# Six small VectorE steps behind another unit, and one pair of GpSimd subtractions inside the loop

## The chip, the cores and the metric

The kernel runs on the eight cores of one Trainium2 chip. Every core computes 256 of the 2048 rows of the output and reads everything it needs from memory itself; the cores don't talk to each other. The time is the device time of the slowest core in microseconds. It was measured in three runs; besides, one execution was taken by the profiler, and the rows below are from that one.

## The reference, cut to what matters

The model is one layer of a Macaron block on z of 2048 x 128: half a feed-forward step, attention with 16 heads of width 64 over all 2048 rows, half a feed-forward step.

```python
x = x + 0.5 * ffn(layernorm(x))          # silu(x Wg^T) * (x Wu^T), then Wd^T; hidden width 384
n = layernorm(x)
q, k, v = (n @ w @ fc + b for w, fc, b in ...)      # each of 16 heads x 64
attn = softmax(q k^T / 8)                # per head, over 2048 keys
x = x + (attn v) @ fco_w + fco_b
x = x + 0.5 * ffn(layernorm(x))
```

## The kernel before, in words

**Blocks and steps.** A core has 256 queries and 16 heads. Two heads with their 256 queries form a block of 512 columns, so there are eight blocks. A block goes over the 2048 keys in eight steps of 256 keys (two tiles of 128), so the big loop has 64 steps. For each step `t` TensorE computes the scores (`scores(t)`, lines 1227 and 1228, two matmuls for each of two tiles: one with the queries QQ and keys, and one with the rounding remainder QL of the queries and two more rows that hold a shift), ScalarE takes their exponential twice (`probabilities(t)`: Ph in 16 bits on line 696, the full one into `work`, which is Pf, on line 706), GpSimd forms what the 16-bit copy lacks (`remainder(t)`, line 539, into Pl), and TensorE multiplies both parts by the values (`products_hi` on line 1272, `products_lo_and_sums` on lines 1296 and 1299).

**The shift.** The exponentials need the largest score of each query. So before a block begins, its scores are computed once more in rough form: 16 units per block, each a matmul of 512 keys by 128 queries (lines 1042 and, for two half-depth ones side by side, 1050), and a maximum by VectorE (line 827, into pm). Units are found well ahead: those of block 1 up to unit 9 before the loop, the rest in the loop's first double cycle, (1,10) to (1,15) and then (2,0), (2,1), (2,2). When all 16 units of a block are there, six small VectorE reductions of 128 x 4 values, `shift_stage(g, 0)` to `(g, 5)`, turn the maxima into the shift (lines 787 to 806). Each waits for the one before. The last one counts up `shift_ready`; SyncE then moves the result in four copies of 1 KB into two rows of QL (`move_shifts`, line 463), and the first scores of the block wait for them (`shift_written`, line 1217). Block 0's shift goes another way, before the loop.

**Where the stages stand.** `unit_job(unit)` on VectorE takes the maximum of a unit and then the stages that `shift_stages_at(unit)` lists: two behind each of the next block's units 0, 1 and 2. The units themselves alternate between two PSUM banks: a unit's matmul waits until the maximum two units before it has been taken (`job_free`).

**Order.** Every engine's order is written out by hand. Before the loop there are lists of steps (`TENSOR_BEFORE`, `SCALAR_BEFORE`, `VECTOR_BEFORE`, `POOL_BEFORE`). In the loop TensorE goes by double cycles of four steps: scores of four steps (`t` to `t + 3`), between them the unit matmuls in named slots and the high products of steps `t - 2` to `t + 1`, and at the end the low products of these four steps. Double cycle 1 begins with `scores(2)`, double cycle 3 with `scores(6)`, so `scores(8)`, block 1's first, is the third of double cycle 3. In double cycle 1 units (1,15) and (2,0) are the slot "fourth product", two halves side by side, and (2,1) and (2,2) the slot "remainders" behind the low products of steps 0 to 3. Six steps of Ph and Pl are kept (`RING`), two of Pf and of the scores' banks.

**The queries' remainder.** QL's first 64 rows are the difference between the queries and their rounded form, one pair of subtractions per block (lines 571 and 573, 64 x 256 each), on GpSimd for blocks 2 to 7. `POOL_BEFORE` ends with "scores 0", "scores 1" (the remainders of steps 0 and 1) and "qp 7", the pair of the last block, whose scores begin with step 56. The loop over the other remainders (line 584) comes after that.

Of the kernel before, what the change touches and what calls it, by code (L numbers as in the profile page):

```python
# [15 lines left out]
F32 = mybir.dt.float32  # L16
# [3 lines left out]
ALU = mybir.AluOpType  # L20
# [6 lines left out]
HEADS, DK = 16, 64  # L27
# [22 lines left out]
UNITS = TPB * NTB  # L50
# [15 lines left out]
SHIFT_STAGES = 6  # L66
# [6 lines left out]
def each(*steps):  # L73

    return [(text.split()[0], int(text.split()[1])) for text in steps]


def maxima(block, first, last):
# [32 lines left out]
    *maxima(1, 3, 7), *maxima(1, 7, 8), *maxima(1, 9, 10), *maxima(1, 8, 9))  # L111
POOL_BEFORE = each(
    "ln0 0", "ln0 1", "ln0 2", "ln0 3", "HP0 3", "HP0 4", "HP0 5", "HP0 6", "ln1 0", "HP0 7", "HP0 8", "ln1 1",
    "ln1 2", "ln1 3", "bv_fo 0", "qp 2", "xb 0", "qp 3", "qp 4", "qp 6", "qp 5", "scores 0", "scores 1", "qp 7")
AFTER = each("ln2 0", "norm2 0", "T2 0", "rewarm 0", "H2 0", "H2 1", "H2 2", "D2 0")


# [28 lines left out]


VECTOR_QUERIES = [step for step in VECTOR_BEFORE if step[0] == "qp"]
HANDED_ON = [step for step in POOL_BEFORE if step[0] == "qp"]
VECTOR_NORMS = [step for step in VECTOR_BEFORE + AFTER if step[0] in ("norm0", "norm1", "norm2")]  # L150
SCALAR_NORMS = [step for step in SCALAR_BEFORE if step[0] in ("norm0", "norm1")]
FACTORS = [step for step in POOL_BEFORE + AFTER if step[0] in ("ln0", "ln1", "ln2")]
# [15 lines left out]

def shift_stages_at(unit):

    block, n = divmod(UNITS * unit[0] + unit[1] - UNITS, UNITS)
    stages = range(STAGES_PER_UNIT * n, min(STAGES_PER_UNIT * (n + 1), SHIFT_STAGES))
    return [(block, stage) for stage in stages] if block >= 1 else []


SINGLE = CYCLES - 1
# [54 lines left out]
def build(nc, z, wq, wk, wv, fcq_w, fcq_b, fck_w, fck_b, fcv_w, fcv_b, fco_w, fco_b, w_gate, w_up, w_down,  # L231
          out):
    ctx = ExitStack()
    with ctx:
# [76 lines left out]
        QQ = sb("QQ", [P, BLOCKS * QB], F32R)  # L311
        QL = sb("QL", [P, BLOCKS * QB], F32R)
# [35 lines left out]
        handed_used = sem("handed_used")  # L348
# [17 lines left out]
        block = ctx.enter_context(nc.Block())  # L366

        def wait_emptied(engine, what, i):
            bank, use = bank_and_use(what, i)
            engine.wait_ge(gen_free[bank], use)  # L370
# [20 lines left out]
        def handed_buffer(what, i):  # L391
            return handed[:, HANDED_ON.index((what, i)) % HANDED_RING, :]

        def half(a):
            return slice(DK * a, DK * (a + 1))

        def queries_of(g, a):
            return slice(QB * g + OWN * a, QB * g + OWN * (a + 1))
# [85 lines left out]
        @block.gpsimd  # L484
        def _(pool):
            def fill(ins, n):
                ins.then_inc(const_ready, 1)
                pool.wait_ge(const_ready, n)

            fill(nc.gpsimd.memset(ident[:, :], 0.0), 1)  # L490
            fill(nc.gpsimd.affine_select(out=ident[:, :], in_=ident[:, :], compare_op=ALU.not_equal, fill=1.0,  # L491
                                         base=0, pattern=[[-1, P]], channel_multiplier=1), 2)
            fill(nc.gpsimd.memset(minus_half[:, :], -0.5), 3)
            fill(nc.gpsimd.memset(K1[DK:SCORE_ROWS, :].bitcast(F32), 1.0), 4)
            fill(nc.gpsimd.memset(ones[:, :], 1.0), 5)
            fill(nc.gpsimd.memset(ones16[:, :], 1.0), 6)
            fill(nc.gpsimd.memset(fkT[:, :, :], 0.0), 7)
            links = [0]

            def link(ins):  # L500

                links[0] += 1
                ins.then_inc(pool_chain, 1)
                pool.wait_ge(pool_chain, links[0])

            def norm_factors(what, i):

                tiles = tiles_of(what, i)
                own = slice(tiles[0], tiles[-1] + 1)
                needs_offset = ("norm" + what[-1], i) in SCALAR_NORMS  # L510

                pool.wait_ge(stats_ready, NORMS.index((what, i)) + 1)
                if needs_offset:
                    nc.gpsimd.tensor_scalar(minus_mean[:, own], meanvar[:, own, 0], -1.0, None, ALU.mult)
                link(nc.gpsimd.tensor_scalar(var_eps[:, own], meanvar[:, own, 1], EPS, None, ALU.add))
                power = nc.gpsimd.tensor_tensor(rstd[:, own], var_eps[:, own], minus_half[:, 0:len(tiles)], ALU.pow)
                if needs_offset:
                    link(power)
                    power = nc.gpsimd.tensor_tensor(offset[:, own], minus_mean[:, own], rstd[:, own], ALU.mult)
                power.then_inc(factors_ready, 1)  # L520

            def hidden_lo(i):

                k = SPLIT_STEPS.index(("H0", i))
                b, c = divmod(i, HC)
                pool.wait_ge(h_hi_ready, k + 1)
                if b >= 2:

                    wait_filled(pool, "D0", b - 2)
                nc.gpsimd.tensor_tensor(h_parts[:, 1, b % 2, c, :], h_raw[:, k % H_RING, :], h_parts[:, 0, b % 2, c, :],  # L530
                                        ALU.subtract).then_inc(h_lo_ready, 1)

            def remainder(t):

                pool.wait_ge(exp_done, t + 1)
                if t >= RING:
                    pool.wait_ge(product_done, t + 1 - RING)
                part = slice(0, QB if t in SHARED else KPS * QB)
                nc.gpsimd.tensor_tensor(Pl[:, t % RING, part], Pf[:, t % 2, part], Ph[:, t % RING, part],  # L539
                                        ALU.subtract).then_inc(lo_ready, 1)  # L540

            for what, i in POOL_BEFORE:
                if what == "scores":
                    remainder(i)
                elif what in ("ln0", "ln1"):
                    norm_factors(what, i)
                elif what == "HP0":
                    hidden_lo(i)
                elif what == "bv_fo":

                    wait_emptied(pool, "biases", 0)
                    pool.wait_ge(fc_in["fo"], 16 * 2)
                    link(nc.gpsimd.tensor_tensor(bv_products, fo[:, :, :], bv[:, :].unsqueeze(2).to_broadcast(
                        [P, PAIRS, EMBED]), ALU.mult))
                    n = PAIRS // 2
                    while n > 1:
                        link(nc.gpsimd.tensor_tensor(bv_products[:, 0:n, :], bv_products[:, 0:n, :],
                                                     bv_products[:, n:2 * n, :], ALU.add))
                        n //= 2
                    nc.gpsimd.tensor_tensor(bv_products[:, 0, :], bv_products[:, 0, :], bv_products[:, 1, :],  # L560
                                            ALU.add).then_inc(bv_fo_ready, 1)
                elif what in ("norm0", "norm1"):
                    pool.wait_ge(factors_ready, FACTORS.index(("ln" + what[-1], i)) + 1)
                    for t in tiles_of(what, i):
                        last = nc.gpsimd.tensor_scalar(XN[:, t, :], X[:, t, :], meanvar[:, t, 0:1], rstd[:, t:t + 1],
                                                       ALU.subtract, ALU.mult)
                    last.then_inc(pool_xn_ready, 1)
                elif what == "qp":

                    wait_emptied(pool, what, i)  # L570
                    link(nc.gpsimd.tensor_tensor(QL[0:DK, queries_of(i, 0)], handed_buffer(what, i)[half(0), :],
                                                 QQ[half(0), queries_of(i, 0)].bitcast(F32), ALU.subtract))
                    nc.gpsimd.tensor_tensor(QL[0:DK, queries_of(i, 1)], handed_buffer(what, i)[half(1), :],
                                            QQ[half(1), queries_of(i, 1)].bitcast(F32), ALU.subtract
                                            ).then_inc(handed_used, 1)

                    pool.wait_ge(handed_used, HANDED_ON.index((what, i)) + 1)
                elif what == "xb":
                    wait_emptied(pool, "bout", 0)
                    wait_emptied(pool, "T1", 0)  # L580
                    for t in range(OWN_TILES):
                        nc.gpsimd.tensor_tensor(X[:, t, :], X[:, t, :], bout[:, :], ALU.add).then_inc(x_biased, 1)

            for t in range(EARLY, STEPS - 1):
                remainder(t)
            norm_factors("ln2", 0)

        @block.scalar
        def _(act):
# [14 lines left out]
            def around(what, i):  # L604
# [58 lines left out]
                elif what == "qp":  # L663
# [3 lines left out]
                    last.then_inc(hi_ready, 1)  # L667
                    if (what, i) in HANDED_ON:
                        n = HANDED_ON.index((what, i))
                        if n >= HANDED_RING:  # L670
# [730 lines left out]
```

## Time and profile before

| what | value |
|---|---|
| median of three runs | 240.04 us (239.58 to 240.41) |
| the profiled execution | 239.07 us |
| its slowest core, span | 236.8 us (cores 234.3 to 236.8) |
| granted TensorE clock by core, 0 to 7 | 0.993, 0.992, 0.993, 0.993, 1.000, 0.993, 0.993, 0.991 |
| busy: TensorE, VectorE, ScalarE, GpSimd | 95%, 66%, 74%, 70% |

The span runs from a core's first instruction to its last; the device time has 2.3 us around it. All times in rows are microseconds from the start of the span unless they are marked as ns. Engines are PE (TensorE matmul), PEld (its weight load), DVE (VectorE), ACT (ScalarE), POOL (GpSimd) and SP (SyncE; SPq are its DMA issues). Matmuls are pipelined: they start 0.2 to 0.25 us apart where 0.4 us is shown for one. The granted clock is the share of full speed that the chip let TensorE have.

### The profile page before, as it was taken

The page shows a single profiled execution, that of the slowest core. Times are in us where ns is not written, and L with a number is a line of the kernel's source. Part 1 is how long each engine was busy: PE and PEld are TensorE (multiplying, and loading weights), DVE is VectorE, ACT ScalarE, POOL GpSimd, SP SyncE. Part 2 cuts the span into 40 slices and gives each one's busy share as a digit, 9 for nine tenths or more (in the row PEclk, how much of TensorE's full clock was granted, in tenths as well). Part 3 has the DMA queues.
Part 4 walks back from the last instruction along what each step waited for, and adds up shares of the span by engine and source line. Part 5 has one row for each costly group of instructions (what it writes and reads, how often), then busy time and mean ns, then how long its engine had stood idle before and what let it go on. Part 6 is the DMA issues. An engine that isn't in the chain of part 4 may idle for free.

```text
span 236.6 us, 4369 instructions; the slowest of 8 cores (234.3 to 236.8 us)
## 1 busy us (share of the span) xinstructions
PE 225.9 (95%) x1538; PEld 147.6 (62%) x1538; DVE 155.3 (66%) x373; ACT 175.4 (74%) x252; POOL 164.5 (70%) x128
## 2 busy tenths in 40 slices
PE   7899999999998699999999999999999999999975
PEld 7879878677664446565664755656565464555574
DVE  2598876998684538766864875766676477444452
ACT  3488989877895578597957959768795887989301
POOL 6326852817799956968969878896986986967010
PEclk9999999999999889999999999999999999999999
DMA  5960003253100000000000000000000000000000
GB/s 154 236 133 4 1 3 67 61 122 78 36 0 0 1 3 1 0 1 4 1 1 3 1 1 4 0 0 5 0 1 4 0 1 3 0 4 3 0 0 22
DMA packets 15239, 5.66 MB, mean 24 GB/s; under 512 B 9241, under 2 KB 14514, under 8 KB 15218
## 3 DMA queue, kind: packets, MB, share of 16 engines
q1 hardware_dynamic: 14274, 4.79, 10.3%
q10 hardware_dynamic: 944, 0.59, 1.0%
q8 instruction: 12, 0.20, 0.4%
q14 instruction: 9, 0.07, 0.1%
HBM read 3.09 MB, written 0.13 MB: 14 GB/s over the span
## 4 chain that ended last, share of the span: by engine, by line
PE 85%; POOL 5%; ACT 3%; DVE 2%; issue 2%; DMA 1%; SPq 1%; POOLq 0%; ACTq 0%
PE banks L1227 13%; PE banks L1296 12%; PE banks L1228 11%; PE banks L1272 10%; PE banks L1042 7%; PE banks L1035 5%; PE banks L1050 5%; PE banks L1306 4%; POOL Pl L539 4%; PE banks L1115 3%; PE banks L1014 3%; PE banks L1256 3%; PE banks L1139 2%; PE banks L1151 2%; PE banks L1167 1%
## 5 line engine op out<-in xcount | busy, mean ns | idle before, releaser
L539 POOL TENSOR_TENSOR Pl<-work,Ph 128x1024 f16<-128x1024 f32 (+1 forms) x63 | 126.4, 2027 | 26.9 <-ACT work L706 26.5
L827 DVE TENSOR_REDUCE pm<-banks 128x1 f32<-128x512 f32 x128 | 85.0, 688 | 42.4 <-PE banks L1050 25.8
L696 ACT ACTIVATE Ph<-banks 128x1024 f16<-128x1024 f32 x64 | 66.4, 1037 | 28.1 <-PE banks L1228 28.0
L706 ACT ACTIVATE work<-banks 128x1024 f32<-128x1024 f32 x63 | 65.7, 1043 | 1.6 <-POOL Pl L539 1.6
L1227 PE MATMUL banks<-QQ,KK 128*128 128x512 f32 x128 | 55.5, 434 | 3.0 <-DMA QL<-shift_parts 1.9
L1228 PE MATMUL banks<-QL,K 66*128 66x512 f32 x128 | 51.5, 402 | 0.0
L1272 PE MATMUL banks<-Ph,TT 128*128 128x512 f16 x128 | 38.5, 388 | 0.0
L1042 PE MATMUL banks<-KK,QQ 128*128 128x512 f32 x80 | 36.9, 479 | 0.0
L1227 PEld LDWEIGHTS banks<-QQ,KK 128*128 128x128 f32 x128 | 24.6, 192 | 15.1 <-issue 5.7
L1296 PE MATMUL banks<-Pl,TT 128*32 128x512 f16 x256 | 31.2, 381 | 0.7 <-POOL Pl L539 0.7
L1299 PE MATMUL banks<-Pl,ones 128*32 128x512 f16 x128 | 31.1, 381 | 0.0
L1299 PE MATMUL banks<-Ph,ones 128*32 128x512 f16 x128 | 31.1, 381 | 0.0
L1228 PEld LDWEIGHTS banks<-QL,K 66*128 66x128 f32 x128 | 24.6, 192 | 4.3
L1296 PEld LDWEIGHTS banks<-Pl,TT 128*32 128x32 f16 x256 | 11.1, 96 | 16.2 <-issue 5.0
L1042 PEld LDWEIGHTS banks<-KK,QQ 128*128 128x128 f32 x80 | 15.6, 197 | 7.9 <-issue 1.6
L1272 PEld LDWEIGHTS banks<-Ph,TT 128*128 128x128 f16 x128 | 7.8, 99 | 17.2 <-issue 14.2
L1306 PE MATMUL banks<-ident 128*128 128x128 f32 x90 | 14.0, 315 | 1.5 <-POOL ident L491 1.5
L947 DVE TENSOR_TENSOR Pl<-work,Ph 128x512 f16<-128x512 f32 x11 | 9.8, 894 | 8.7 <-ACT work L706 7.5
L1306 PEld LDWEIGHTS banks<-ident 128*128 128x128 f32 x90 | 13.0, 228 | 2.0 <-POOL ident L491 1.5
L1050 PE MATMUL banks<-KK,QQ 64*128 64x512 f32 x24 | 12.2, 508 | 0.0
L1050 PE MATMUL banks<-XTL,QQ 64*128 64x512 f32 x24 | 12.1, 503 | 0.0
L908 DVE SCALAR_TENSOR_TENSOR X<-banks,rsum,X 128x128 f32<-128x128 f32 x32 | 9.8, 347 | 2.3 <-PE banks L1256 1.8
(146 smaller groups left out, 308.4 us busy)
## 6 DMA issues: line engine op xcount, KB each, us to landing
X<-in_z SPq DMA_DIRECT2D x4, 256.0 KB, 7.2
QQ<-QQ SPq DMA_DIRECT2D x16, 64.0 KB, 2.1
fo_u<-in_fco_w SPq DMA_DIRECT2D x1, 512.0 KB
K<-KK SPq DMA_DIRECT2D x4, 128.0 KB, 2.2
XTL<-KK SPq DMA_DIRECT2D x4, 128.0 KB, 2.3
QL<-shift_parts SPq DMA_DIRECT2D x28, 1.0 KB, 2.0
moved_sums<-fo_u SPq DMA_DIRECT2D x28, 1.0 KB, 2.0
fq<-in_fcq_w SPq DMA_DIRECT2D x1, 256.0 KB, 4.3
```

The costliest lines, as they stand in the source:

```text
L539: nc.gpsimd.tensor_tensor(Pl[:, t % RING, part], Pf[:, t % 2, part], Ph[:, t % RING, part], ALU.subtract).then_inc(lo_ready, 1)
L696: nc.scalar.activation(Ph[:, t % RING, :].rearrange("p (k q) -> p k q", k=KPS), scores, ACT.Exp)
L706: nc.scalar.activation(Pf[:, t % 2, :].rearrange("p (k q) -> p k q", k=KPS), scores, ACT.Exp).then_inc(exp_done, 1)
L827: return nc.vector.reduce_max(pm[:, block_ % 2, tile, chunk:chunk + 1], full, AXX)
L1042: return nc.tensor.matmul(full, every(QQ, QB * block_ + first_of(tile)), KK[:, tokens(chunk)], start=True, stop=True)
L1050: return nc.tensor.matmul(full, every(QQ, QB * block_ + first_of(tile))[half(a), :], keys[half(a), tokens(chunk)], start=True, stop=True)
L1227: nc.tensor.matmul(S[t % 2][:, k, :], KK[:, keys], QQ[:, tokens(g)], start=True, stop=False)
L1228: last = nc.tensor.matmul(S[t % 2][:, k, :], K1[0:SCORE_ROWS, keys], QL[0:SCORE_ROWS, tokens(g)], start=False, stop=True)
L1272: nc.tensor.matmul(UB, TT[:, KPS * js + k, :, :].rearrange("p a d -> p (a d)"), Ph[:, s % RING, QB * k:QB * (k + 1)], start=js == 0 and k ...
L1296: nc.tensor.matmul(UB[rows, :], TT[:, KPS * js + k, 0, rows], lo, start=False, stop=final, skip_group_check=True)
L1299: last = nc.tensor.matmul(SUMB[32 * n:32 * (n + 1), :], ones16[:, :], part, start=first, stop=final)
L1306: nc.tensor.matmul(bank[:, 0:P], ident[:, :], ident[:, :], start=True, stop=True)
```

## The change

The six stages of block 1 run behind the maximum of its own last unit, (1,15), instead of behind (2,0), (2,1) and (2,2); later blocks keep their places. The pair of subtractions "qp 7" leaves the end of `POOL_BEFORE` and stands in GpSimd's loop ahead of `remainder(11)`. Its place in `HANDED_ON`, the order in which the pairs are counted, stays the last.

```diff
-    "ln1 2", "ln1 3", "bv_fo 0", "qp 2", "xb 0", "qp 3", "qp 4", "qp 6", "qp 5", "scores 0", "scores 1", "qp 7")
+    "ln1 2", "ln1 3", "bv_fo 0", "qp 2", "xb 0", "qp 3", "qp 4", "qp 6", "qp 5", "scores 0", "scores 1")
...
-HANDED_ON = [step for step in POOL_BEFORE if step[0] == "qp"]
+LATE_QUERIES, LATE_STEP = ("qp", 7), 11
+HANDED_ON = [step for step in POOL_BEFORE if step[0] == "qp"] + [LATE_QUERIES]
...
 def shift_stages_at(unit):
 
+    if unit == (1, UNITS - 1):
+        return [(1, stage) for stage in range(SHIFT_STAGES)]
     block, n = divmod(UNITS * unit[0] + unit[1] - UNITS, UNITS)
     stages = range(STAGES_PER_UNIT * n, min(STAGES_PER_UNIT * (n + 1), SHIFT_STAGES))
-    return [(block, stage) for stage in stages] if block >= 1 else []
+    return [(block, stage) for stage in stages] if block >= 2 else []
...
+            def left_of_queries(what, i):
+
+                wait_emptied(pool, what, i)
+                link(nc.gpsimd.tensor_tensor(QL[0:DK, queries_of(i, 0)], handed_buffer(what, i)[half(0), :],
+                                             QQ[half(0), queries_of(i, 0)].bitcast(F32), ALU.subtract))
+                nc.gpsimd.tensor_tensor(QL[0:DK, queries_of(i, 1)], handed_buffer(what, i)[half(1), :],
+                                        QQ[half(1), queries_of(i, 1)].bitcast(F32), ALU.subtract
+                                        ).then_inc(handed_used, 1)
+
+                pool.wait_ge(handed_used, HANDED_ON.index((what, i)) + 1)
...
             for t in range(EARLY, STEPS - 1):
+                if t == LATE_STEP:
+                    left_of_queries(*LATE_QUERIES)
                 remainder(t)
```

## Rows read from the trace of the kernel before

**Rows 1.** Spans and mean granted clock of two of the cores.
```profile
core 4: 234.3 us, clock 1.000
...
core 6: 236.8 us, clock 0.993
```
**Rows 2.** TensorE's waits, core 6: total us, times, longest.
```profile
PE banks L1227 <- DMA QL<-shift_parts: 1.8, 1, 1.8
...
PE banks L1296 <- POOL Pl L539: 0.7, 1, 0.7
```
**Rows 3.** Chain of waits of core 6: start us, us, what.
```profile
77.55 0.17 DVE shift_parts L787
...
79.58 1.99 DMA QL<-shift_parts
```
**Rows 4.** TensorE in order of time, core 6: start, us, instruction, [idle before].
```profile
74.81 0.40 PE L1296 MATMUL banks<-Pl,TT 128*32 128x512 f16 x2 [0.74 <-POOL Pl L539]
...
75.35 0.51 PE L1050 MATMUL banks<-KK,QQ 64*128 64x512 f32 x1
...
79.20 0.57 PE L1042 MATMUL banks<-KK,QQ 128*128 128x512 f32 x1
81.62 0.50 PE L1227 MATMUL banks<-QQ,KK 128*128 128x512 f32 x1 [1.84 <-DMA QL<-shift_parts]
...
89.12 0.51 PE L1227 MATMUL banks<-QQ,KK 128*128 128x512 f32 x1
```
**Rows 5.** Two stretches of core 6: engines' busy us, then clock, DMA, GB/s.
```profile
72.10:75.80 3.70, 2.96 (x38) 1.07 (x37) 1.53 (x4) 2.95 (x3) 3.70 (x3) 1.00 0.00 0
...
81.60:85.90 4.30, 4.28 (x12) 2.56 (x13) 0.69 (x1) 1.94 (x2) 2.40 (x2) 0.60 0.00 0
```
**Rows 6.** TensorE in order of time, core 4.
```profile
80.67 0.50 PE L1227 MATMUL banks<-QQ,KK 128*128 128x512 f32 x1 [1.84 <-DMA QL<-shift_parts]
...
86.62 0.51 PE L1227 MATMUL banks<-QQ,KK 128*128 128x512 f32 x1
...
96.44 0.38 PE L1296 MATMUL banks<-Pl,TT 128*32 128x512 f16 x2
```
**Rows 7.** VectorE in order of time, core 6.
```profile
57.62 0.17 DVE L792 TENSOR_REDUCE tops<-pm 128x4 f32<-128x16 f32 x1
...
58.60 0.16 DVE L787 TENSOR_REDUCE shift_parts<-shift 128x4 f32<-128x8 f32 x1
...
72.70 1.29 DVE L827 TENSOR_REDUCE pm<-banks 128x1 f32<-128x512 f32 x2 [1.58 <-PE banks L1050]
...
75.90 0.69 DVE L827 TENSOR_REDUCE pm<-banks 128x1 f32<-128x512 f32 x1 [1.64 <-PE banks L1050]
```
**Rows 8.** GpSimd in order of time, core 6.
```profile
68.90 0.73 POOL L571 TENSOR_TENSOR QL<-handed,QQ 64x256 fp32r<-64x256 f32 x1
...
70.52 12.76 POOL L539 TENSOR_TENSOR Pl<-work,Ph 128x1024 f16<-128x1024 f32 x6
```
**Rows 9.** ScalarE in order of time, core 6.
```profile
69.01 1.04 ACT L706 ACTIVATE work<-banks 128x1024 f32<-128x1024 f32 x1
...
77.96 1.02 ACT L706 ACTIVATE work<-banks 128x1024 f32<-128x1024 f32 x1
```
**Rows 10.** GpSimd in order of time, core 4.
```profile
83.94 4.24 POOL L539 TENSOR_TENSOR Pl<-work,Ph 128x1024 f16<-128x1024 f32 x2 [1.59 <-ACT work L706]
89.88 8.48 POOL L539 TENSOR_TENSOR Pl<-work,Ph 128x1024 f16<-128x1024 f32 x4 [1.69 <-ACT work L706]
100.68 8.45 POOL L539 TENSOR_TENSOR Pl<-work,Ph 128x1024 f16<-128x1024 f32 x4 [2.31 <-ACT work L706]
```
**Rows 11.** The transfers out of shift_parts, core 6, whole span.
```profile
DMA to landing us min/median/max: 1.9/2.0/3.9
```
**Rows 12.** GpSimd's remainders by shape, core 6: busy us, mean ns, idle before.
```profile
L539 POOL TENSOR_TENSOR Pl<-work,Ph 128x1024 f16<-128x1024 f32 x52 | 109.9, 2141 | 21.3 <-ACT work L706 21.1
L539 POOL TENSOR_TENSOR Pl<-work,Ph 128x512 f16<-128x512 f32 x11 | 16.5, 1504 | 5.5 <-ACT work L706 5.5
```

More of the change, by code:

```diff
@@ L568, in _ @@
                 elif what == "qp":
[L570 to L577, printed above, removed]
+                    left_of_queries(what, i)
                 elif what == "xb":
```

## The prediction

> **What bounds the kernel now.** I read the views in this order. First the spans and clocks of the cores: seven of eight show a granted TensorE clock just under 1 (core 6's row stands for them), core 4 shows 1.000 and is the shortest by about 2 us [rows 1]. Then TensorE's waits over the whole span of the slowest core, core 6: the longest one behind a transfer happens once, 1.8 us, for the copy of the shift rows into QL; only one wait on GpSimd is left, 0.7 us [rows 2]. Inside the big loop TensorE waits for almost nothing else, so the loop is TensorE's own work, and whatever holds TensorE once moves the end by as much.
>
> Then the chain of waits around that stall: the sixth shift stage of block 1 ends at 77.72 (77.55 + 0.17), SyncE issues its four copies one after the other, the last transfer starts at 79.58 and lands at 81.57 [rows 3]. TensorE's timeline there: its last maxima matmul ends at 79.77 (79.20 + 0.57), the first score matmul of step 8 starts at 81.62 after 1.84 us of nothing, and step 10 starts at 89.12 [rows 4]. The reader should see one thing more. The granted clock is 1.00 in the stretch before the stall and 0.60 on the mean in the 4.3 us after it [rows 5], so most of these 4.3 us ran at the lower of the two levels, 1.2 of 2.4 GHz. From step 8 to step 10 core 6 takes 89.12 - 81.62 = 7.50 us; core 4, with the same wait but an undisturbed clock, takes 86.62 - 80.67 = 5.95 us [rows 4, 6]. The stall thus costs 1.84 us itself and 1.55 us behind it.
>
> **Does a gain there reach the end?** From step 10 to the end core 6 takes 236.8 - 89.12 = 147.68 us and core 4 takes 234.3 - 86.62 = 147.68 us [rows 1, 4, 6]. Core 4 came there 2.5 us earlier and kept all of it. So I pass the whole gain on.
>
> **The six stages: what moves.** Nothing is added or removed: six small VectorE reductions change place, and four 1 KB transfers follow. Before, two stages stood behind each of units (2,0), (2,1), (2,2); after, all six stand behind (1,15). VectorE takes (1,15) and (2,0) from 72.70, in 1.29 us together [rows 7]. One maxima reduction is 0.69 us when alone, so (1,15) ends at about 73.39. The stages of block 0, which already run as one chain, show the price: first start 57.62, sixth start 58.60, so (58.60 - 57.62) / 5 = 0.196 us from one to the next, and 0.16 us for the last [rows 7]. With the 0.03 us that lie between two stages (0.196 less 0.16) as handover the chain begins at 73.42 and ends at 73.42 + 5 x 0.196 + 0.16 = 74.56, against 77.72. Issues and landing move with it by 3.16 us: the rows land at 81.57 - 3.16 = 78.41. SyncE has nothing else to issue in between (its next transfers are the sums of block 0, which come after the products of step 7). TensorE arrives for step 8 at about 79.7, so the wait goes with 1.3 us to spare. First part of the sum: -1.84.
>
> **What the chain delays.** Behind the chain on VectorE stands the maxima reduction of (2,0), and for that waits the matmul of unit (2,2), because the two job banks alternate. (2,0) starts at 73.42 + 6 x 0.196 = 74.60 and ends at 75.29; TensorE sees it at about 75.33. If the matmul-fed reduction slips in right behind the last stage's start it is some 0.14 earlier, 75.2. Before, TensorE was at (2,1) and (2,2) at 75.35 [rows 4]. So the new wait stands exactly where TensorE stands now, and the pair costs nothing: I take 75.30, a gain of 0.05, with ends of 0 and 0.15. The far bound on the gain's side is the 0.74 us below, were (2,2) not held at all; on the loss's side 0.3 us, were the first stage to start that much later than I set it.
>
> **The queries' remainder leaves the front.** The pair of subtractions sits on GpSimd from 68.90 until remainder 2 starts at 70.52: 1.62 us [rows 8]. Without it remainder 2 starts at 68.90 and remainder 3 at 68.90 + 2.13 = 71.03 (six take 12.76, 2.13 each [rows 8]); its exponentials are there at 69.01 + 1.04 = 70.05 [rows 9]. It is done at 73.16 instead of 74.78, so TensorE's 0.74 us wait for it at 74.81 goes [rows 2, 4], and TensorE issues the half of (2,1) at 75.35 - 0.74 = 74.61. There it meets the wait for (2,0) worked out above and stands still from some 74.6 plus a half tile to 75.3. One wait takes the place of the other; this edit is cover for the chain and worth almost nothing by itself.
>
> **The queries' remainder inside the loop.** Same 1.62 us, now ahead of remainder 11. Core 4 is the model for this stretch, as its clock is whole. GpSimd stands idle for 1.69 us and then does remainders 10 to 13 in 8.48 us, 2.12 each, from 89.88 [rows 10]. With the pair in: remainder 10 ends at 92.00, the pair at 93.62, remainder 11 at 95.74. TensorE's first matmul on it is at 96.44 [rows 6]: 0.70 us to spare. Remainder 13 ends at 99.98, and 14 cannot start before 100.68 [rows 10], so GpSimd has caught up by then. ScalarE's second exponential of step 13 waits for remainder 11 until 95.74 and ends near 96.8; its two of step 14 end where remainder 14 starts, so they begin near 98.6 and are not touched. GpSimd enters this stretch later relative to TensorE than on core 4: remainder 6 still has to wait for its exponentials, done at 77.96 + 1.02 = 78.98 [rows 9], and two remainders of 2.13 end at 83.24, 3.52 after step 8 starts at 79.72, where core 4's remainder 8 started 3.27 after it (83.94 - 80.67) [rows 6, 10]. That is 0.25 of the 1.69 idle, so the cost is nothing. Without that cover it would be up to 1.62.
>
> **What is late next.** Step 8 also needs the exponentials of step 6, at 78.98: 0.74 us before 79.72. No new stall there.
>
> **Sum.** -1.84 (wait) - 1.55 (clock behind it) - 0.05 (units) + 0 (GpSimd) = -3.44 us. The profiled execution took 239.07 us, so 235.6 for one like it; the span of core 6 goes to about 233.4. The median of the runs shown is 240.04, 0.97 above the profiled execution, and the forecast of the median is 240.04 - 3.44 = 236.6 us.
>
> **A rule that speaks against it.** The clock is whole in the stretch with the 0.74 us gap (the row is core 6's; the other seven read the same 1.00), and fell after the 1.84 us gap on seven of eight, so a gap of about 0.7 us at (2,2) should leave it whole [rows 1, 5]. The Trainium skill, "TensorE: Matmul & The Clock Gate", section "A second HAM failure mode: psum-queue depth-cycling", says that short idle moments between groups of matmuls can also make the clock fall and rise, and its Part 1 that the chip's view of activity runs free of the kernel, so that one kernel comes out differently from run to run. Core 4 beside the others agrees with the second; no row of before shows the first. By it the second term of the sum could be lost.
>
> **Rivals.**
> - The clock falls elsewhere: the new gap at (2,2), or one near it, takes it instead. For it: the fall is no fixed thing, core 4 had the same stall without it. Against: the 0.74 us gap in the same place left 1.00 [rows 5]. One core of eight is enough, as the slowest counts. Gain 1.84 + 0.05 = 1.89: 238.15 us.
> - The rows land late: the transfers of this line take 1.9 to 3.9 us to land, 2.0 mostly [rows 11]. At 3.9 they land 1.9 later, at 80.3, and TensorE waits 0.6: 237.2 us.
> - It does not do what it says: the stages behind (1,15) are held by something I don't see and land as before. Then only the 0.74 at remainder 3 is won: 239.3 us.
> - Swallowed: GpSimd or ScalarE sets the pace of the loop and the end stays, 240 us. For it: remainders fill 8.48 us of the 10.80 from 89.88 to 100.68 [rows 10]. Against: the 147.68 twice, above.
> - Slower: the pair in the loop holds remainder 11 beyond 96.44, TensorE stops there and the clock falls in that place. Then 1.89 of gain is left to lose, and it decides at a stop of 1.89 us, a pair of 1.62 + 0.70 + 1.89 = 4.2 us, 2.6 times its length. To be 0.72 us slower than before takes 4.9 us: 240.8 us. The worst stretching that rows show on GpSimd is the half-width remainder, 1504 ns where half of a whole one is 1071, 1.4 times [rows 12]; the pair would then be 2.27 us and stay inside the 0.70.
>
> **How the numbers follow.** Forecast 0.70; clock 0.12; late landing 0.05; not done 0.02; swallowed 0.06; slower 0.05. Below about 0.7 us (0.3%) no change can be told. Faster is the first four, 0.89; same 0.06; slower 0.05. The range: on the low side the forecast with the whole 0.74 won (235.9) and half a microsecond for the spread of the runs (239.58 to 240.41); on the high side the clock's rival with its spread: 235.3 to 238.4.
>
> **What would show it.** Right: no wait of TensorE on QL at step 8; SyncE's first issue for block 1 near 74.6; clock 1.00 on all cores through the loop; steps 8 to 10 in 5.95 us; a wait of TensorE for VectorE of some 0.7 us at (2,2), and none on GpSimd at remainder 3 or 11; 147.7 us from step 10 to the end. Wrong: a clock below 0.995 on the slowest core, a wait on GpSimd near remainder 11, or a tail longer than 147.7.

## The result and the profile after

The changed kernel takes 236.63 us, the median of four runs (236.08 to 238.22), against 240.1 us for the kernel before (239.58 to 240.41): ratio 0.987, 95% interval 0.983 to 0.991. A second set of six runs, beside runs of the kernel before on the same chip (median 239.33), gave 0.986 (0.984 to 0.988). The forecast was 236.6 us. Two runs further on, one of the kernel before (265.29) and one of the stages behind (2,0) (263.67), had several cores at a granted clock down to 0.82 and stand in no median and no ratio here.

The profiled execution took 236.91 us. Spans and clocks of two of its cores:

```profile
core 4: 232.2 us, clock 1.000
...
core 6: 234.8 us, clock 0.998
```

Core 4, which had kept its clock before [rows 1], is 2.1 us shorter. Core 6 is still the longest, for two reasons that lie outside the changed stretch. In this execution it waits 2.0 us for weights at the start, as the first of these lines of TensorE's waits on it shows (total, times, longest); before, the same line has 0.6. And its copy of the output ends 3.4 us after VectorE's last instruction, where it was 2.3. So the comparisons below use a stretch that neither end touches: from TensorE's matmul of unit (1,15) to the start of VectorE's last instruction ahead of the output copy. On core 6 before it began here:

```profile
72.15 0.51 PE L1050 MATMUL banks<-KK,QQ 64*128 64x512 f32 x1
```

The waits after the change:

```profile
PE banks L1022 <- ACT w_f L633: 2.0, 2, 1.4
...
PE banks L1235 <- ACT work L714: 0.5, 2, 0.3
PE banks L1058 <- DVE pm L835: 0.3, 1, 0.3
```

The list answers [rows 2]: neither the wait on QL nor the one on GpSimd at remainder 3 is in it. A small one on VectorE is new, at the half-depth unit matmuls (line 1058 is 1050 of before).

The timeline of TensorE on core 6, where it answers [rows 4] (1235 was 1227, 1304 was 1296; the order is start, us, instruction, idle time before it):

```profile
72.83 0.51 PE L1058 MATMUL banks<-KK,QQ 64*128 64x512 f32 x1
...
75.11 0.51 PE L1058 MATMUL banks<-KK,QQ 64*128 64x512 f32 x1
75.90 0.50 PE L1058 MATMUL banks<-XTL,QQ 64*128 64x512 f32 x1 [0.28 <-DVE pm L835]
76.33 0.51 PE L1235 MATMUL banks<-QQ,KK 128*128 128x512 f32 x1
...
79.71 0.58 PE L1050 MATMUL banks<-KK,QQ 128*128 128x512 f32 x1
80.12 0.39 PE L1235 MATMUL banks<-QQ,KK 128*128 128x512 f32 x1
80.35 0.40 PE L1236 MATMUL banks<-QL,K 66*128 66x512 f32 x1
...
85.93 0.51 PE L1235 MATMUL banks<-QQ,KK 128*128 128x512 f32 x1
...
95.74 0.38 PE L1304 MATMUL banks<-Pl,TT 128*32 128x512 f16 x2
```

Read it as five stations: unit (1,15) at 72.83, the pair (2,1) and (2,2) at 75.11 and 75.90 (no longer side by side), step 6 at 76.33, step 8 at 80.12 and step 10 at 85.93. Steps 8 to 10 take 5.81 us, and step 8 has no wait of its own. The granted clock in the two stretches that answer [rows 5] is 1.00 in both:

```profile
72.80:76.30 3.50, 3.22 (x37) 1.34 (x36) 2.72 (x9) 1.93 (x2) 3.50 (x3) 1.00 0.00 0
80.10:84.40 4.30, 4.30 (x32) 2.38 (x34) 2.25 (x5) 4.30 (x6) 4.30 (x3) 1.00 0.00 0
```

VectorE and SyncE on core 6. The maximum of (1,15), the first and the sixth stage, the maximum of (2,0) directly behind (with two more in its line), and SyncE's four issues, after (line 466) and before (line 463):

```profile
73.37 0.69 DVE L835 TENSOR_REDUCE pm<-banks 128x1 f32<-128x512 f32 x1 [1.59 <-PE banks L1058]
74.10 0.17 DVE L800 TENSOR_REDUCE tops<-pm 128x4 f32<-128x16 f32 x1
...
75.08 0.16 DVE L795 TENSOR_REDUCE shift_parts<-shift 128x4 f32<-128x8 f32 x1
75.16 1.97 DVE L835 TENSOR_REDUCE pm<-banks 128x1 f32<-128x512 f32 x3
```
```profile
75.27 2.45 SPq L466 DMA_DIRECT2D QL<-shift_parts  x4
```
```profile
77.74 2.45 SPq L463 DMA_DIRECT2D QL<-shift_parts  x4
```

The six stages take 75.24 - 74.10 = 1.14 us, and the first issue follows 2.4 us after (1,15) reached TensorE, where it was 5.6 before (77.74 - 72.15).

GpSimd on core 6 around the moved pair:

```profile
89.19 2.14 POOL L542 TENSOR_TENSOR Pl<-work,Ph 128x1024 f16<-128x1024 f32 x1 [1.15 <-ACT work L714]
91.30 0.72 POOL L548 TENSOR_TENSOR QL<-handed,QQ 64x256 fp32r<-64x256 f32 x1
92.09 0.73 POOL L550 TENSOR_TENSOR QL<-handed,QQ 64x256 fp32r<-64x256 f32 x1
92.90 6.34 POOL L542 TENSOR_TENSOR Pl<-work,Ph 128x1024 f16<-128x1024 f32 x3
99.98 2.15 POOL L542 TENSOR_TENSOR Pl<-work,Ph 128x1024 f16<-128x1024 f32 x1 [0.74 <-ACT work L714]
```

Remainder 11 begins at 92.90 and ends 2.11 later, at 95.01. TensorE uses it at 95.74, so 0.73 us of cover are left, and by remainder 14 GpSimd waits again.

Over all cores the stretch from (1,15) to the last instruction was 161.60 to 161.95 us on the seven cores whose clock fell (median 161.66) and 160.35 on core 4. Now it is 157.81 to 158.17 on all eight (median 158.07). The medians differ by 3.59 us on the seven; core 4 gained 2.30. In parts, with the range over the seven cores before and over all eight after:

| from | before, us | core 4 before | after, us |
|---|---|---|---|
| (1,15) to step 6 | 3.59 to 3.65 | 3.65 | 3.49 to 3.51 |
| step 6 to step 8 | 5.79 to 5.83 | 5.81 | 3.79 to 3.83 |
| step 8 to step 10 | 7.48 to 7.50 | 5.95 | 5.80 to 5.81 |
| step 10 to the last instruction | 144.67 to 145.04 | 144.94 | 144.71 to 145.07 |

By step 10 the seven cores had gained 3.79 to 3.88 us (median 3.83). Some of that is lost behind step 10 on cores 1, 2, 3 and 5: the copies of a later block's shift land there some 5 us after their first issue, and TensorE's weight load waits 0.27 to 0.47 us for them. This is core 1:

```profile
159.10 0.19 PEld L1235 LDWEIGHTS banks<-QQ,KK 128*128 128x128 f32 x1 [0.45 <-DMA QL<-shift_parts]
```

The filled stall below, which leaves every stage in its old place, shows such waits on four cores too (0.21 to 0.50), so they occur without the change as well; in the profile of before only core 3 has one (0.2).

### The profile page after: what moved, and what is told of

It reads as the page before. It is cut to its first block, busy times and chain, and to the rows that moved or that the text cites. A ratio compares the mean times of both kernels' runs of the same rounds, so it can differ in the third digit from the quotient of the medians.

```text
span 234.8 us, 4368 instructions; the slowest of 8 cores (232.2 to 234.8 us)
## 1 busy us (share of the span) xinstructions
PE 224.0 (95%) x1538; PEld 146.4 (62%) x1538; DVE 155.6 (66%) x373; ACT 175.2 (75%) x252; POOL 164.5 (70%) x128
## 4 chain that ended last, share of the span: by engine, by line
PE 88%; DMA 3%; DVE 3%; ACT 2%; issue 2%; POOLq 0%; ACTq 0%; POOL 0%
PE banks L1235 14%; PE banks L1236 12%; PE banks L1304 12%; PE banks L1280 11%; PE banks L1050 9%; PE banks L1043 5%; PE banks L1058 5%; PE banks L1123 3%; DMA w_int<-in_w_up 3%; PE banks L1022 3%; PE banks L1264 3%; PE banks L1147 2%; PE banks L1159 2%; PE banks L1175 1%; PE banks L1314 1%
## 5 line engine op out<-in xcount | busy, mean ns | idle before, releaser
L1235 PE MATMUL banks<-QQ,KK 128*128 128x512 f32 x128 | 54.7, 428 | 1.2 <-DVE QL L900 0.6
L1236 PE MATMUL banks<-QL,K 66*128 66x512 f32 x128 | 50.8, 397 | 0.0
L1280 PE MATMUL banks<-Ph,TT 128*128 128x512 f16 x128 | 38.0, 384 | 0.0
L1314 PE MATMUL banks<-ident 128*128 128x128 f32 x90 | 13.4, 306 | 1.5 <-POOL ident L494 1.5
L1314 PEld LDWEIGHTS banks<-ident 128*128 128x128 f32 x90 | 12.4, 219 | 2.0 <-POOL ident L494 1.5
L518 POOL TENSOR_SCALAR var_eps<-meanvar 128x4 f32<-128x4 f32 (+1 forms) x9 | 2.0, 226 | 13.2 <-DVE meanvar L761 12.8
```

Source lines behind the costliest of these rows:

```text
L1235: nc.tensor.matmul(S[t % 2][:, k, :], KK[:, keys], QQ[:, tokens(g)], start=True, stop=False)
L1236: last = nc.tensor.matmul(S[t % 2][:, k, :], K1[0:SCORE_ROWS, keys], QL[0:SCORE_ROWS, tokens(g)], start=False, stop=True)
L1280: nc.tensor.matmul(UB, TT[:, KPS * js + k, :, :].rearrange("p a d -> p (a d)"), Ph[:, s % RING, QB * k:QB * (k + 1)], start=js == 0 and k ...
L1314: nc.tensor.matmul(bank[:, 0:P], ident[:, :], ident[:, :], start=True, stop=True)
```

## The experiments

The first four ran on one chip and the last four on another. "Stretch" is the one above, median of the eight cores or of the cores named; ratios are to the kernel before on the same chip, whose median was 239.6 us beside the first four and 239.3 beside the last four.

| kernel | median us | ratio, 95% interval | stretch us |
|---|---|---|---|
| before (the profiled execution above) | 240.1 | 1 | seven cores 161.66; core 4 160.35 |
| changed | 236.63 | 0.987, 0.983 to 0.991 | 158.07 |
| stages only | 235.77 | 0.983, 0.980 to 0.986 | 158.1 |
| pair only | 238.40 | 0.994, 0.993 to 0.996 | five cores 159.2; three 160.9 |
| stall filled | 237.69 | 0.991, 0.989 to 0.994 | 160.3 |
| stages behind (2,0) | 235.4 | 0.981, 0.978 to 0.984 | 157.6 |
| pair three times | 240.87 | 1.007, 1.004 to 1.010 | six cores 163.7; two 162.0 |
| pair twice | 236.67 | 0.989, 0.986 to 0.991 | 159.1 |
| two queues | 236.02 | 0.986, 0.984 to 0.988 | 157.4 |
| changed, again | 236.28 | 0.986, 0.984 to 0.988 | 158.0 |

**The stages alone.** The kernel before, with the new `shift_stages_at`; "qp 7" stays in `POOL_BEFORE`.

```diff
+    if unit == (1, UNITS - 1):
+        return [(1, stage) for stage in range(SHIFT_STAGES)]
...
-    return [(block, stage) for stage in stages] if block >= 1 else []
+    return [(block, stage) for stage in stages] if block >= 2 else []
```

> Only the six stages of block 1 move; the GpSimd pair 'qp 7' stays at the front. My theory (the stages carry the whole gain, the pair is cover only for a wait that is replaced): TensorE keeps its 0.7 us wait for remainder 3, arrives at units (2,1) and (2,2) when the maximum of (2,0) is just taken, and from there all is as in the changed kernel. From unit (1,15) to the last output step 158.1 to 158.4 us against 161.65 before; median about 236.7, ratio 0.986. Rival (the pair brings its own 0.74 us): 0.74 us slower than the changed kernel, near 237.4, ratio 0.989.

Measured: a stretch of 157.9 to 158.3 us, the same as the changed kernel within 0.1; the rival's 0.74 is not there. TensorE and VectorE in order of time on that run's slowest core show why:

```profile
74.74 0.39 PE L1298 MATMUL banks<-Pl,TT 128*32 128x512 f16 x2 [0.71 <-POOL Pl L541]
...
75.29 0.51 PE L1052 MATMUL banks<-KK,QQ 64*128 64x512 f32 x1
75.29 0.50 PE L1052 MATMUL banks<-XTL,QQ 64*128 64x512 f32 x1
```
```profile
74.45 0.68 DVE L829 TENSOR_REDUCE pm<-banks 128x1 f32<-128x512 f32 x1
```

The wait for remainder 3 is there, and behind it (2,1) and (2,2) start side by side without a wait. By then (2,0) has been taken: its maximum starts at 74.45 and lasts 0.68. The stages carry the gain; with the stages where the change puts them, the pair's move brings 0.1 us up to step 6 (3.50 us from (1,15) instead of 3.60 to 3.65), of which the whole stretch shows no more than 0.06.

**The pair alone.** The changed kernel, with the stages where they were.

```diff
-    if unit == (1, UNITS - 1):
-        return [(1, stage) for stage in range(SHIFT_STAGES)]
...
-    return [(block, stage) for stage in stages] if block >= 2 else []
+    return [(block, stage) for stage in stages] if block >= 1 else []
```

> Only the pair 'qp 7' moves into the loop; the stages stay behind (2,0), (2,1), (2,2). My theory: TensorE's 0.74 us wait at remainder 3 goes, units (2,1) and (2,2), the stages, the landing and step 8 all come 0.74 us earlier, the 1.84 us wait and the slow clock behind it stay: 160.9 from unit (1,15) to the last output step, median about 239.4, ratio 0.997. Rival (the wait on QL is not driven by these units): the wait grows to 2.6 us and the time stays, ratio 1.000. Rival (the pair costs time in the loop): TensorE waits for GpSimd at remainder 11, ratio above 1.000.

Measured: the wait is as long as before. TensorE's wait on its slowest core, core 4, and the granted clock behind the stall on core 4 and on core 0:

```profile
PE banks L1233 <- DMA QL<-shift_parts: 1.8, 1, 1.8
```
```profile
80.70:85.00 4.30, 4.30 (x12) 2.47 (x13) 0.69 (x1) 1.96 (x3) 2.38 (x2) 0.60 0.00 0
```
```profile
80.70:85.00 4.30, 4.30 (x31) 2.29 (x34) 1.43 (x3) 3.26 (x4) 2.67 (x2) 1.00 0.00 0
```

Step 6 and step 8 come 0.9 us sooner on all cores, where 0.74 was expected, and the wait of 1.80 to 1.87 us ahead of step 8 stays: 160.8 to 161.2 us on the three cores whose clock fell, as expected, and 159.1 to 159.5 on the five where it held. Why the clock held on five cores here and on one in the profile of before is not shown; whether it does differs from run to run of one kernel. The median, 238.4, came lower than the 239.4 expected. The cores that held don't explain it, since the slowest core counts and had a fallen clock in nine of the ten runs; 0.2 us is what the wait at remainder 3 was worth beyond 0.74, 0.5 that the kernel before was faster beside this run (239.6 instead of 240.1), and the rest is open. Behind step 10 the loop pays nothing for the pair (144.67 to 145.09 us).

**The stall filled.** The kernel before, with seven matmuls ahead of step 8 whose results are overwritten by it.

```diff
                         wait_emptied(pe, "nm", 0)
                     else:
+                        if g == 1:
+                            pe.wait_ge(exp_done, t - 1)
+                            keep_warm(gate_banks[0], 7)
                         pe.wait_ge(shift_written, SHIFT_MOVES * g)
```

> The kernel before with seven matmuls of 128 columns, whose results nobody reads, put into the wait ahead of step 8 (0.22 us each, 1.6 of the 1.84 us). Nothing else moves, the shift rows land as late as before. My theory (the slow clock is the price of the idle time): the granted clock stays 1.00 on all cores, step 8 starts where it did, steps 8 to 10 take 5.95 instead of 7.50 us, and 1.3 to 1.55 us are won: median about 238.6, ratio 0.994. Rival (the slow clock has another cause, such as the work ahead of the stall or eight cores at once): the clock still falls to 0.6 behind step 8 and the time stays, ratio 1.000.

Measured: TensorE on its slowest core is busy with the seven through the gap, and step 8 starts at 81.85 with 0.27 us of wait left (each of the seven shows as two records). The clock in 1.6 us of the gap and in the 4.3 us behind it, columns as in the stretches above:

```profile
79.86 1.72 PE L1309 MATMUL banks<-ident 128*128 128x128 f32 x14
81.85 0.51 PE L1230 MATMUL banks<-QQ,KK 128*128 128x512 f32 x1 [0.27 <-DMA QL<-shift_parts]
```
```profile
79.60:81.20 1.60, 1.60 (x15) 1.56 (x15) 1.15 (x2) 1.47 (x2) 1.60 (x1) 1.00 0.14 2
81.20:85.50 4.30, 4.03 (x19) 2.24 (x17) 0.69 (x1) 2.39 (x3) 2.73 (x3) 1.00 0.02 4
```

All eight cores keep 0.999 or 1.000 and the stretch is 160.1 to 160.6 us: as on core 4 of the kernel before. Nothing but TensorE's idleness was changed, so the idle time is what brought the clock down. Steps 8 to 10 take 5.92 to 5.95 us instead of 7.48 to 7.50: the fall was worth 1.55 us there, as expected, and 161.66 - 160.27, about 1.4, over the whole stretch.

**The stages one unit later.** The changed kernel with the stages behind the maximum of (2,0).

```diff
-    if unit == (1, UNITS - 1):
+    if unit == (2, 0):
         return [(1, stage) for stage in range(SHIFT_STAGES)]
```

> The changed kernel, but the six stages stand behind the maximum of (2,0) instead of (1,15). My theory (the new wait of (2,2) for the maximum of (2,0) costs 0.78 us that the pair's departure had freed): the wait at (2,2) goes, TensorE is 0.78 us earlier at step 6; the stages end 0.6 us later, the rows land near 79.6 on the profiled core where step 8 is reached near 79.35, so 0.25 us of wait come back and the clock stays whole. Net 0.4 to 0.5 us faster than the changed kernel, 157.6 from unit (1,15) to the last output step, median about 236.2, ratio 0.984. Rival (the wait at (2,2) costs nothing, something else holds step 6): same as the changed kernel or slower by the later landing, 236.6 to 236.9.

Measured: 157.4 to 157.7, 0.5 us less than the changed kernel, as expected. The pair of units runs side by side again, and the rows land just when TensorE comes for them. TensorE, and then the chain, of its slowest core:

```profile
74.58 0.50 PE L1058 MATMUL banks<-XTL,QQ 64*128 64x512 f32 x1
75.02 0.51 PE L1235 MATMUL banks<-QQ,KK 128*128 128x512 f32 x1
```
```profile
77.03 1.99 DMA QL<-shift_parts
79.01 0.04 issue
79.06 0.51 PE banks L1235
```

Step 8 starts 4.04 us after step 6 here, against 3.79 in the changed kernel: of the 0.78 us freed at (2,2), 0.25 go to the landing, and steps 8 to 10 take 5.91 to 5.95 us where the changed kernel takes 5.80. The wait at (2,2) is therefore a real cost of the place chosen for the stages.

**The pair three times.** The changed kernel; ahead of `remainder(11)` the two subtractions are done three times, each with the same result.

```diff
                 if t == LATE_STEP:
+                    for _ in range(2):
+                        left_again(*LATE_QUERIES)
                     left_of_queries(*LATE_QUERIES)
```

> The changed kernel, but the pair 'qp 7' ahead of remainder 11 is done three times over with the same result, 4.86 instead of 1.62 us on GpSimd: the slower rival of the prediction, made to happen. My theory (0.73 us of cover, then TensorE stops): remainder 11 ends 3.24 us later, TensorE stops 2.5 us for GpSimd at the low product of step 11, refilling takes 0.2 us, and the clock falls behind that stop on some cores at least: from unit (1,15) to the last output step 160.8 us where the clock stays whole and 162.1 where it falls, against 158.05 for the changed kernel and 161.65 for the one before; ratio 0.996 to 1.004. Rival (remainders have more slack, the loop catches up): less than 159.

Measured: slower than before, 240.87 us. Its TensorE stops for GpSimd, and the clock of the next stretches on the same core (core 6) is as low as 0.50; the last lines are two of its cores.

```profile
98.33 0.39 PE L1313 MATMUL banks<-Pl,TT 128*32 128x512 f16 x2 [2.34 <-POOL Pl L542]
```
```profile
96.00:100.00 4.00, 1.67 (x12) 0.91 (x13) 0.83 (x4) 1.03 (x1) 3.92 (x3) 0.92 0.08 1
100.00:104.00 4.00, 4.00 (x11) 2.71 (x10) 1.42 (x4) 2.38 (x3) 3.04 (x3) 0.50 0.00 0
104.00:108.00 4.00, 4.00 (x14) 2.32 (x13) 2.40 (x4) 2.07 (x3) 3.71 (x2) 0.73 0.00 0
```
```profile
core 3: 237.0 us, clock 0.993
...
core 6: 239.4 us, clock 0.985
```

The stop is 2.33 to 2.38 us on the eight cores, close to the 2.5 worked out, and nothing is caught up later. Two cores lose 4.0 us in all (162.0), as expected; on the other six the clock stays down longer (0.985 or 0.986 over the span instead of 0.993) and they lose 5.4 to 5.8. That second size was not expected; it is taken up below.

**The pair twice.** The same with one repetition.

> The same with the pair done twice, 3.24 us. My theory: TensorE stops 0.9 us at the low product of step 11 (1.62 less 0.73 of cover), plus up to 0.2 for refilling; the clock stays whole, as it did with gaps of 0.7 and 0.8 us: 159.0 to 159.2 from unit (1,15) to the last output step, ratio 0.988 to 0.990. Rival (a stop here brings the clock down whatever its length): 160.4. Rival (full cover): 158.05 as without it.

Measured: 158.75 to 159.6, median 159.1. TensorE's stop on the slowest core:

```profile
96.74 0.39 PE L1313 MATMUL banks<-Pl,TT 128*32 128x512 f16 x2 [0.75 <-POOL Pl L542]
```

The clock is 0.999 or 1.000 on all cores. So the cover is about the 0.73 us read from the trace, a stop of 0.75 (0.73 to 0.79 over the cores) costs about 1.0 with what surrounds it, and it left the clock alone here.

**Two queues for the copies.** The variant with the stages behind (2,0); ScalarE issues two of block 1's four copies.

```diff
-                for part in range(2):
+                for part in range(1 if g == 1 else 2):
...
                     probabilities(2 * cycle + 1)
+                if cycle == 2:
+                    act.wait_ge(shift_ready, 2)
+                    for a in range(2):
+                        act.dma_start(QL[DK + 1:DK + 2, queries_of(1, a)].bitcast(F32),
+                                      shift_parts[:, 1, OWN_TILES * a:OWN_TILES * (a + 1)]
+                                      ).then_inc(shift_written, 16)
```

> The stages behind (2,0) as before in this study, and two of the four copies of block 1's shift rows are issued by ScalarE, which is idle then, instead of SyncE. My theory (in the variant with the stages behind (2,0) the rows land 0.2 us after TensorE could have begun step 8): they land about 1.2 us sooner, step 8 follows the last maxima matmul without a gap, 0.24 us are won: 157.3 from unit (1,15) to the last output step against 157.57. Rival (ScalarE's issues delay its exponentials of step 6, which step 8 needs): a wait for ScalarE of some 0.3 us takes its place, 157.6 or more.

> The changed kernel unaltered, beside the others on the same chip: 158.05 from unit (1,15) to the last output step, ratio 0.985. If the two-queue variant is 0.7 us faster as its trace should say, its ratio is 0.982.

Measured: SyncE's and ScalarE's issues run beside each other on its slowest core,

```profile
76.24 1.15 SPq L466 DMA_DIRECT2D QL<-shift_parts  x2
```
```profile
76.25 1.31 ACTq L741 DMA_DIRECT2D QL<-shift_parts  x2
```

and the stretch is 157.1 to 157.3 us on cores 1, 3, 5 and 7, the expected 0.3 better than without, but 157.5 to 157.7 on the other four. The trace shows part of what holds those four, and it is the rival. Step 8 follows the last maxima matmul without a wait on all eight (3.82 us from step 6 instead of 4.04 to 4.08). But ScalarE's own issues take 1.31 us on cores 1, 3, 5 and 7 and 1.43 on cores 0, 2, 4 and 6, and its exponentials of step 6 begin 1.61 and 1.73 us after that step's first matmul, where they began after 1.25. ScalarE, and TensorE's weight load for step 9, on core 0:

```profile
75.18 1.43 ACTq L741 DMA_DIRECT2D QL<-shift_parts  x2
76.71 1.03 ACT L704 ACTIVATE Ph<-banks 128x1024 f16<-128x1024 f32 x1 [2.40 <-PE banks L1242]
```
```profile
80.54 0.19 PEld L1241 LDWEIGHTS banks<-QQ,KK 128*128 128x128 f32 x1 [0.37 <-ACT work L714]
```

Steps 8 to 10 then take 5.91 to 5.92 us on the four quicker cores and 6.03 to 6.05 on the others, so by step 10 the second queue has won 0.26 and 0.16 us. The rest of the difference between the two groups lies behind step 10 (144.69 to 144.81 us against 144.95 to 145.10) and was there in the kernel before too (144.67 to 144.74 against 144.92 to 145.04). In device time the variant is not told apart from the changed kernel beside it (0.9857 against 0.9861); the stretch's 0.6 us lie within what the start and the output copy vary from run to run. The stages behind (2,0), with one queue, are as good and simpler.

## Why the prediction was right

**What bounded the kernel** was read rightly. The wait on QL and the clock behind it were the only large things between TensorE and the end, and what was won there arrived but for what single late copies of a later block took back: from step 10 to VectorE's last instruction core 6 took 144.92 us before (234.04 - 89.12) and 145.02 after (230.95 - 85.93). The rival that GpSimd or ScalarE swallows the gain is out, and the pair three times shows it from the other side: a stop is not caught up either. In all 26 runs of the kernel before beside the experiments that stand in the medians, between one and six cores read a clock of 0.993 or less, and the slowest core was one of them; so the slowest core has the clock's term to gain even when most cores keep theirs.

**The wait** was mis-sized, 1.84 where about 2.17 was to be had. From step 6 to step 8 core 6 took 81.62 - 75.79 = 5.83 us and takes 80.12 - 76.33 = 3.79, which is 2.04 less; from step 8 to step 10 it takes 5.81, where core 4 with its whole clock had taken 5.95, another 0.14. The idle time in a row counts from the drawn end of the matmul before. After the change step 8 starts 0.41 us behind the start of the last maxima matmul, which is drawn 0.58 long, so it comes 0.17 ahead of that end; and the second score matmul follows the first after 0.23 us, where core 4 needed 0.34 behind its stop. The prediction took the idle figure as the cost. The pair twice shows the same: 0.75 us of idle time, 1.0 us lost.

**The clock** was taken at 1.55, from core 6 alone, and that was right: steps 8 to 10 took 7.48 to 7.50 us on the seven cores and 5.95 on core 4, and the filled stall took 1.55 off the seven. That it would stay whole was right too: the gap that is left reads 0.28 on TensorE's row, and about 0.8 counted from (2,1) to (2,2), and no core of the two profiled executions of the changed kernel showed a fall in the loop. The Trainium skill, "TensorE: Matmul & The Clock Gate", section "A second HAM failure mode: psum-queue depth-cycling", speaks of frequent short idle moments between groups of matmuls that make the clock fall and rise. Behind single gaps of 0.25 to 0.79 us in the loop no traced execution here shows a fall. The rival built on it is not quite out: one of the changed kernel's first four runs took 238.22 us, with core 1 at a clock of 0.993 and 3 us longer than its neighbours. No trace of that run exists, so where the clock fell in it stays open.

**The units** came out as argued. The chain started 0.04 us behind (1,15), six stages took 1.14, and the maximum of (2,0) slipped in at 75.16, 0.08 behind the start of the sixth, so that (1,15) to step 6 takes 3.50 us instead of 3.64: a gain of 0.14, the far end of the 0 to 0.15 given, not the 0.05 taken. The stages alone show the step: without the pair's move nearly the same time is reached.

**The landing** was as sized. The issue came 3.2 us earlier relative to (1,15); with the same 3.83 us from issue to landing the rows are there at 79.1, 1.0 us ahead of step 8, where 1.3 was predicted. The late landing of the rivals did not meet block 1 but a later block, at 0.27 to 0.47 us of waiting on four cores instead of 0.6.

**GpSimd inside the loop** came out at 0.73 us of cover for 0.70 predicted, and the pair at 1.60 for 1.62. The slower rival was rightly built but its price was too low: at 4.86 us the pair makes the kernel 1.5 us slower than before, where the prediction put the point of 0.72 us slower at 4.9, because on most cores the clock stayed down longer behind this stop than behind the 1.84 us wait.

The sum was 3.44, and 3.83 was won by step 10: 0.33 more from the wait, 0.09 more from the units, the clock as taken. At the end of the stretch 3.59 is left, since late copies behind step 10 took some back on four cores, and in the medians, with the start and the output copy, 3.47 (240.1 - 236.63). That the median of 236.63 falls on the forecast of 236.6 to the tenth is therefore luck; the path and the clock were right, the wait was taken too small, and what offset that was not foreseen.

## What to carry to other kernels

When one wait on the bounding engine is removed, look at the granted clock behind it: here about two fifths of what was won by step 10 (1.55 of 3.83 us) was the slow stretch after the wait, and it could be priced ahead of time because one core of eight had the wait without the slow stretch. A chain of small dependent steps that ends in a transfer belongs as early as its inputs allow, but whatever shares its engine is pushed back by the length of the chain, so follow that to the engine that bounds; here one place later, with the pair out of the way, was 0.5 us better. The idle time that a row shows is the lower end of what a stop costs.

## What the runs showed of the hardware

- Behind the same wait of 1.8 us the clock fell on seven of eight cores in one profiled execution and on three of eight in another, and in 26 other runs of the kernel before on one to six cores. Behind stops of 2.33 to 2.38 us it fell on eight of eight in the profiled execution and on four to eight in the other six runs. Behind gaps of 0.25 to 0.79 us in the loop no trace shows a fall.
- The length of one gap does not settle it: on core 3 of the two-queues execution TensorE stood idle for 2.01 us at 8.4 us, ahead of the loop, and the granted clock stayed at 1.00 until the loop was over.
- In the profiled executions falls in the loop come in two sizes: 0.993 over the span, costing 1.55 us between steps 8 and 10, and 0.985 or 0.986, costing about 1.7 us more (163.7 against 162.0).
- A stop of TensorE costs more than the idle time in its row: 2.2 us for 1.84, 1.0 for 0.75, 0.9 for 0.74 (remainder 3, in the pair alone), and 0.8 for 0.28 at (2,2), where two matmuls that had run side by side now run one after the other.
- Two queues issue small copies side by side: two each take 1.15 us on SyncE and 1.31 or 1.43 on ScalarE, where one queue takes 2.45 us for four; ScalarE's next work began 0.36 to 0.48 us later for it.
